# A graph network's count stage: a ring of four units of one-hots, and three one-hot instructions per 32 visits

## The edit

`sta` and `mov` hold four units, and the loops of VectorE and TensorE do four units in an iteration. The one-hots of the row and of the block and the packed one-hot are made for 32 visits by one instruction each, at every second unit, in two buffers of twice the size; `sta` and `mov` are still made for 16 visits by one instruction each.

```diff
 UNIT = 2 * UV
-HOTS = 2 * UNIT
+RING = 4
+HOTS = RING * UNIT
...
-        self.row_hot = ctx.enter_context(nc.sbuf_tensor("ba_row", [P, 2, UV, VR, 2], BF16))
-        self.hi_hot = ctx.enter_context(nc.sbuf_tensor("ba_hi", [P, 2, UV, NB, 2], BF16))
-        self.packed = ctx.enter_context(nc.sbuf_tensor("ba_packed", [P, 2, UV, CW, 2], BF16))
+        self.row_hot = ctx.enter_context(nc.sbuf_tensor("ba_row", [P, 2, 2 * UV, VR, 2], BF16))
+        self.hi_hot = ctx.enter_context(nc.sbuf_tensor("ba_hi", [P, 2, 2 * UV, NB, 2], BF16))
+        self.packed = ctx.enter_context(nc.sbuf_tensor("ba_packed", [P, 2, 2 * UV, CW, 2], BF16))
...
-        row, hi, packed = self.row_hot[:, par, :, :, :], self.hi_hot[:, par, :, :, :], self.packed[:, par, :, :, :]
-        ve.wait_ge(self.s_hot, t + 1)
-        pairs_of_one_hots(ve, row, c.iota2, c.row[:, visits], VR, UV).then_inc(self.s_row, UNIT)
-        pairs_of_one_hots(ve, hi, c.iota2, c.hi[:, visits], NB, UV).then_inc(self.s_parts, UNIT)
-        ve.wait_ge(self.s_row, t + UNIT)
-        ve.scalar_tensor_tensor(out=packed, in0=row[:, :, 0:CW, :], scalar=LOW, in1=row[:, :, CW:VR, :], op0=ALU.mult, op1=ALU.add).then_inc(self.s_parts, UNIT)
+        row, hi, packed = (x[:, par // 2, :, :, :] for x in (self.row_hot, self.hi_hot, self.packed))
+        if par % 2 == 0:
+            both = bass.DynSlice(t, 2 * UNIT)
+            ve.wait_ge(self.s_hot, t + 1)
+            pairs_of_one_hots(ve, row, c.iota2, c.row[:, both], VR, 2 * UV).then_inc(self.s_row, 2 * UNIT)
+            pairs_of_one_hots(ve, hi, c.iota2, c.hi[:, both], NB, 2 * UV).then_inc(self.s_parts, 2 * UNIT)
+            ve.wait_ge(self.s_row, t + 2 * UNIT)
+            ve.scalar_tensor_tensor(out=packed, in0=row[:, :, 0:CW, :], scalar=LOW, in1=row[:, :, CW:VR, :], op0=ALU.mult, op1=ALU.add).then_inc(self.s_parts, 2 * UNIT)
+        half = slice(par % 2 * UV, (par % 2 + 1) * UV)
+        hi, packed = hi[:, half, :, :], packed[:, half, :, :]
         ve.wait_ge(self.s_vis, t + UNIT)
         pairs_of_one_hots(ve, self.sta[:, u, :, :], c.iota2, c.lo[:, visits], P, UV)
-        ve.wait_ge(self.s_parts, t * 2 + 2 * UNIT)
+        ve.wait_ge(self.s_parts, t * 2 + (4 - 2 * (par % 2)) * UNIT)
...
         with nc.vector.Fori(0, NVISV // HOTS) as i:
-            for par in range(2):
+            for par in range(RING):
                 b.hots(i * HOTS + par * UNIT, par)
         with nc.tensor.Fori(0, NVISV // HOTS) as i:
             needed = b.needed(i)
-            for par in range(2):
-                b.visits(i * HOTS + par * UNIT, 2 * i + par, par, needed)
+            for par in range(RING):
+                b.visits(i * HOTS + par * UNIT, RING * i + par, par, needed)
```

## What the kernel has to compute

```python
h = jnp.maximum(_layernorm(x, axis=-1), 0.0)
msgs = h[src]                                            # 200,000 rows
neigh = jax.ops.segment_sum(msgs, dst, num_segments=N)   # N = 6250
h = (1.0 + EPS) * h + neigh
x = x + (jax.nn.relu(h @ W1 + b1) @ W2 + b2)
...
```

## Baseline

| what | before |
|---|---|
| median of 3 runs | 4794.54 us |
| the profiled execution, its time and its span | 4784.78 us, 4782.4 us |
| TensorE matmul busy over the span | 3820.3 us (80%) |
| VectorE busy over the span | 3577.3 us (75%) |
| count matmuls (`ba_ps`) | 2,368 from 405.5 us on, the last starts at 1107.7 us |
| from 405 to 800 us | 1,424 of these matmuls, granted clock 0.64 |
| from 800 to 916 us | 256 of them, granted clock 0.56 |
| from 916 to 1108 us | 688 of them, granted clock 0.67 |

### Profiler output for the unedited kernel

How to read it: one execution, slowest core, us unless ns; L and a number is a source line. 1 busy time by engine, 2 the same in 40 slices (tenths; PEclk the granted TensorE clock), 3 DMA queues, 4 the chain that set the end, 5 groups by cost and what they waited for, 6 DMA issues and landing times. The chain is left out here.

```text
span 4782.4 us, 94157 instructions
## 1 busy us (share of the span) xinstructions
PE 3820.3 (80%) x26748; PEld 2828.4 (59%) x26749; DVE 3577.3 (75%) x4995; ACT 1543.6 (32%) x2987; POOL 2698.0 (56%) x2304
## 2 busy tenths in 40 slices
PE   5775555454999688888888888888886359999999
PEld 3444443343999355555555555555554359988888
DVE  4516888988887899999999999999997689940000
ACT  3472344463113101223334444455553421120000
POOL 4430068603996777777777777777774458830000
PEclk9897665566999799999999999999997579999999
DMA  7684565243664544555555666666665446678887
GB/s 197 192 251 118 130 243 186 123 171 152 229 228 156 149 110 118 146 149 152 168 166 178 182 189 190 200 200 203 203 203 180 153 148 230 237 254 290 306 290 260
DMA packets 594218, 912.44 MB, mean 191 GB/s; under 512 B 107140, under 2 KB 519187, under 8 KB 574862
## 3 DMA queue, kind: packets, MB, share of 16 engines
q1 hardware_dynamic: 412752, 521.23, 32.8%
q10 hardware_dynamic: 117359, 250.68, 14.5%
q0 software_dynamic: 63984, 139.16, 12.0%
HBM read 608.73 MB, written 311.95 MB: 193 GB/s over the span
## 5 line engine op out<-in xcount | busy, mean ns | idle before, releaser
L1806 POOL DMA_INDIRECT at_qg<-q_d,at_slot x1616 | 1603.0, 992 | 540.4 <-issue 489.8
L1016 PE MATMUL bw_ps<-bw_mov,bw_sta 128*128 128x392 bf16 x7056 | 1599.9, 351 | 34.2 <-issue 9.3
L1016 PEld LDWEIGHTS bw_ps<-bw_mov,bw_sta 128*128 128x128 bf16 x7056 | 644.6, 102 | 386.0 <-issue 125.2
L2110 PE MATMUL at_psk<-at_kp,at_hot 128*128 x4848 | 604.8, 234 | 228.7 <-DVE at_qg L2185 181.7
L2110 PEld LDWEIGHTS at_psk<-at_kp,at_hot 128*128 128x128 bf16 x4848 | 438.9, 102 | 554.5 <-issue 347.2
L918 PE MATMUL ba_ps<-ba_mov,ba_sta 128*128 128x196 bf16 x2368 | 385.7, 335 | 329.9 <-issue 122.2
L999 DVE TENSOR_TENSOR bw_sta<-bw_raw,kw 128x1024 bf16<-128x1024 bf16 x882 | 563.9, 692 | 0.0
L918 PEld LDWEIGHTS ba_ps<-ba_mov,ba_sta 128*128 128x128 bf16 x2368 | 294.3, 124 | 421.3 <-issue 377.8
L843 DVE TENSOR_TENSOR bw_mov<-bw_ps,lo 128x3136 bf16<-128x3136 f16 x294 | 523.9, 1782 | 14.0 <-PE bw_ps L1016 12.9
L1596 PE MATMUL at_p3t<-tile,room 128*128 128x256 f32 (+1 forms) x2450 | 525.6, 376 | 4.6 <-ACT room L1179 4.6
L1596 PEld LDWEIGHTS at_p3t<-tile,room 128*128 128x128 f32 x2450 | 458.3, 191 | 65.2 <-issue 4.8
(11 more groups left out here) (555 smaller groups left out, 5166.4 us busy)
## 6 DMA issues: line engine op xcount, KB each, us to landing
tile<-adw_d SPq DMA_DIRECT2D x23, 6272.0 KB, 18.7
adw_d<-xall ACTq DMA_DIRECT2D x65, 1568.0 KB
adj_d<-ba_stage ACTq DMA_DIRECT2D x50, 1568.0 KB, 5.2
l0raw<-adj_d SPq DMA_DIRECT2D x50, 1568.0 KB, 6.6
tile<-adj_d SPq DMA_DIRECT2D x50, 1568.0 KB, 6.5
adw_d<-bw_stage ACTq DMA_DIRECT2D x33, 1568.0 KB
at_rel<-rel_d SPq DMA_DIRECT2D x101, 512.0 KB
et_attr<-in_edge_attr SPq DMA_DIRECT2D x48, 1024.0 KB
```

The costliest lines, as they stand in the source:

```text
L1016: ins = pe.matmul(self.ps[:, bass.DynSlice(place, WCOL)], self.sta[:, k, u // 2, :, u % 2], self.mov[:, u // 2, :, u % 2], start=False, st ...
L1806: pool.indirect_dma_start(out=self.rows[:, ring, b, :], out_offset=None, in_=self.q_d[:, :], in_offset=bass.IndirectOffsetOnAxis(ap=self.s ...
L2110: ins = pe.matmul(ps_k[:, at:at + KW], hot[:, par, sum(ROUNDS[:r]) + u, :], kp[:].rearrange("p j k n -> p (j k n)")[:, bass.DynSlice(place ...
```

## On the chip

Run time went down by 0.71%.

The changed kernel takes 4757.83 us (median of 3 runs, 4751.44 to 4760.7) against 4794.54 us. The ratio is 0.9929, 95% interval 0.9913 to 0.9945: some 34 us faster (26 to 42), less than half of the 79 us that were forecast. The profiled execution took 4760.7 us, with a span of 4758.9 us.

The account below looks back on a forecast made before the run. The prediction took loop heads and VectorE and TensorE waiting on each other to bound the count stage: 0.6 us less a unit over 132 units, 79 us off 4794.5, gives about 4715 us, 8 in 10 between 4670 and 4770 us.

Parts of the forecast that it names:

- the long one: Count stage: TensorE's 3.18 us gap before a loop iteration's first unit, read as loop head plus coupling; the second's is 0.67 us.
- the coupling of two engines: Count stage: VectorE and TensorE at most two units apart; running four ahead removes most of VectorE's 0.7 us wait.
- A mean head of 2.9 us: TensorE's loop head, met once in four units; its gaps become 1.2 us a unit instead of 1.8.
- 0.67 us before every other unit: TensorE's gap before units not at the loop's head, counted three times in four units towards the 1.2 us mean.
- VectorE's floor near 3.5 us a unit: Count stage: VectorE unblocked, 3.59 us less perhaps 0.1 us by merging; at this floor all 132 units save about 125 us.
- Nothing from the stretch in which GpSimd computes its gate: From 800 to 916 us GpSimd's gate slows VectorE and only 16 units pass; no gain expected.
- The way to the slower side: Loop head costing twice as much and more, or ScalarE's clears taking the whole wait: 4815 us; slower given 0.05.
- If the waits for ScalarE take half of the gain back: Count stage: the eviction's waits take back half of the saving, leaving 4755 us.

## Afterwards

### Why the prediction was wrong in size

The direction was right and the size was not: 79 us were forecast, 37 us of the medians came (34 by the ratio, 4794.54 to 4757.83 us). **Main cause: in the count stage TensorE's own instruction queue sets the pace, and most of what it spends is untouched by the change.** For every unit of 16 products it loads 16 registers from a table in SBUF and then needs 2.35 us to send the products off, one after the other: in a stage of 702.2 us before and 672.1 us after, that is 264.6 and 262.6 us of loads, and 148 x 2.35 = 348 us in both. What the change did take away in the stage is 37 of 74 loop heads, about 18 us, and about 10 us of waits, most of them for VectorE while GpSimd computes its gate. With the stores of the count matrix fed from DRAM, so that they no longer slowed the loads, the loads fell by 66.9 us and the stage by 57.3 us, with VectorE's instructions unchanged, and the kernel took 4734.87 us where the changed kernel's instructions took 4778.07 us on the same chip.

Point by point:

- *"I read the long one as the head of the loop plus the coupling of two engines that may be only two units apart."* This step failed, in both halves. The coupling was not there: from 420 to 785 us, before the gate, each unit's operand was ready at least 1.8 us before TensorE began it, before the change already. After it the lead grew to a median of 10.8 us, and TensorE's idle time until 800 us stayed at 174.7 us against 173.9 us, for 93 units instead of 89. Most of the waits that the trace puts down to VectorE were register loads, with the operand ready 3.6 to 4.4 us ahead; and the 62.6 us that VectorE waited for TensorE were waits for free buffers, off the path.
- *A mean head of 2.9 us, met half as often, and 0.67 us before every other unit.* These terms were mis-sized. In the trace of before the gaps until 800 us average 2.6 us at the head and 1.1 us inside an iteration; 0.67 us was a short one. And the gap at the head was in good part register loads, 1.11 us undisturbed and up to 3.87 us beside a store, and these follow the number of units and stores, not that of iterations. The bare head, which is the distance of two units' starts across it less the distance within an iteration, costs 4.32 - 3.46 = 0.86 us before and 4.57 - 3.46 = 1.11 us after; of these 0.34 and 0.59 us load table values, whose number is the same in both. About 0.5 us is saved for each head that goes, some 18 us for 37; the loop of four alone, with the old buffers and one-hots, gained 14 us (8 to 20).
- *VectorE's floor near 3.5 us a unit.* Measured: 3.48 us. Right, but off the path: TensorE's queue has 3.46 us within an iteration as its own floor, and 4.25 us in the mean with heads and stretched loads.
- *Nothing from the stretch in which GpSimd computes its gate.* Also wrong, to the other side. There VectorE is the bound: the merged instructions cut its unit from 7.18 to 6.27 us, and the ring brings two finished units more into the gate. 290 products passed from 800 to 916 us instead of 256, two units or about 9 us. With the loop of four alone the ratio to the kernel before was 0.9971, with ring and loop but without merging 0.9934, with merging and loop but without the ring 0.9957, with all 0.9929: ring and loop carry most of it, and what merging adds to them is within the intervals.
- *The way to the slower side, a head that costs twice as much.* The head grew only from 0.86 to 1.11 us, for the four table values more per load; it was no risk. ScalarE's clears were none either: from 420 to 785 us the loads, the sending of the products and the loop heads leave under 3 us of TensorE's time for all waits.
- *If the waits for ScalarE take half of the gain back, 4755 us.* The time came out 3 us from this, but by luck: the clears took nothing back, and the gain that was to be halved was not there.

What stays open: the ring (without merging) gained 18 us over the loop alone, and its trace shows 12 us less of waits in the stage, of which longer loads take 8 back; single traces, in which the time after the stage varies from 3672 to 3689 us, cannot place the others. Why the loads were longer in that trace is open too. The undisturbed part of the load, 148 x 1.11 = 164 us, was not taken away by itself. Halving the registers by packing two places in one added 1.07 us of other queue work a unit for the 0.71 us that it saved, and the kernel took 4802.71 us.

### What to carry to other kernels

Where an engine's idle time is put down to "issue", or to a releaser that had been done for microseconds, look at its queue before you blame its partners: ask the trace for the lines that load registers and branch, since their time is in no busy column. A constant distance between starts while the work's own duration changes (3.46 us with matmuls of 2.12 or of 2.79 us) was here the mark of a queue that sets the pace. A deeper ring then gives the other engine a lead that helps only where the other engine is slow (here the gate), and saving loads by register arithmetic pays only if the arithmetic is cheaper than the loads: here it cost 1.07 us a unit and saved 0.71 us.

### What the runs showed of the hardware

A register load on TensorE's queue took 1.11 us for 16 values, 0.59 us for 8 and 0.34 us for 4, nearly in proportion. Beside a store that read SBUF it took up to 3.87 us: in the kernel after, the 49 loads over 1.3 us ran while the stores' queue moved some 293 GB/s (bytes of that queue's packets in the first 1.1 us of each load), the others while it moved some 20 GB/s. Fed from DRAM, stores of the same size left the mean at 1.17 us instead of 1.53 us, and at 1.20 us instead of 2.76 us for the loads that began while that queue moved more than 330 GB/s.

The Trainium skill, page "SBUF — State Buffer", section "SBUF: two separate sides", says that engine ports and DMA ports are disjoint, that no DMA is slowed by a compute operation nor the other way round, and that on the engines' side TensorE never waits on anyone. That section speaks of compute operations and does not say how a register load reads SBUF; for such a load the measurement differs from its rule. It was stretched from 1.11 to as much as 3.87 us beside a DMA that read SBUF, and the run with stores from DRAM shows that the reading of SBUF was what did it.

In the gate the usual 1.78 us of the moving operand's instruction became 5.85 us beside an operation of GpSimd that ran 5.26 us; the timeline of the kernel before:

```profile
855.32 5.26 POOL L1246 TENSOR_TENSOR ga_prod<-ga_hid,ga_w 128x1568 f32<-128x1568 f32 x1
...
856.37 5.85 DVE L898 TENSOR_TENSOR ba_mov<-ba_hi,ba_packed 128x3136 bf16<-128x3136 bf16 x1
```

The same section of that page says that VectorE and GpSimd share a pair of ports under an exclusive lock, which a VectorE instruction with two inputs in SBUF needs against a GpSimd one that reads SBUF, and that the later one waits for the whole instruction; for these two instructions the trace agrees: 856.37 us lies in the middle of GpSimd's operation (855.32 to 860.58 us), and VectorE's ends 1.6 us after it, close to its usual duration.
